# One program for a graph layer and an attention layer: the adjacency streamed by column group through a ring, attention by groups of 64 own queries

## The chip, the cores and the metric

The kernel runs on the 8 cores of one Trainium2 chip. Every core runs the same program on its own arrays, without talking to the others: each computes the whole graph layer (all 2048 tokens) and the attention and feed-forward part for its own 256 tokens, 16 out of each tile of 128. The metric is the time of the slowest core in microseconds, from the first to the last instruction and what the launch adds. TensorE is PE in the tables (PEld is its weight load), VectorE is DVE, ScalarE is ACT, GpSimd is POOL, SyncE is SP; SP issues every DMA in both kernels. "Granted clock" is the share of TensorE's full 2.4 GHz that the chip allows; its two levels are 1.0 and 0.5.

## What is computed

N = 2048 tokens, H = 128 features, 4 heads of D = 32, and 4 query sets ("e") for each head. Biases and the second half are shortened here.

```python
xn = layernorm(x)                                   # 2048 x 128
edge = einsum('ij,ji->i', adj, adj)                 # row sums of adj * adj.T
x = x + concat(xn, adj @ xn, edge) @ weight + bias  # graph layer
sx = layernorm(x) @ hl_w.T + hl_b                   # split in 4 heads
q = sx @ wq (4 per head);  k = sx @ wk;  v = sx @ wv
att = softmax(q @ k.T * D**0.5 + causal)            # for each head and each e
out = att @ v                                       # 4 x 32 features for a head
mixed = sum_e out_e * softmax(out @ gate_w + gate_b)_e
y = layernorm(ffn(layernorm(mixed + sx)))           # block-diagonal 32 x 32 products
x = x + y * softmax(y @ fgate_w)
```

## The kernel before

It is three programs in a row with a barrier between them: `graph`, `attend`, `finish`. Tokens are ordered so that a core's own 16 stand first in each tile of 128 (NT = 16 tiles, in NG = 4 groups of 4 tiles, GW = 512 columns).

`graph`: adj, transposed, comes in as 16 blocks of 1 MB (4 tiles by 512 columns) that all stay in memory (`adj[P, NG, NT, GW]`, 128 KB per partition). y = xn @ W is made first, and `acc[g] += y[c].T @ adj[g, c]` (L661) runs for the four column groups g and sixteen tiles c. The edge term needs each pair of tiles only once: a strip of adj's rows (L325) is multiplied by the block in memory on DVE with a row sum (`edge_product`, L455), and POOL adds the product into `col_sums` (L398) for the other triangle; `col_sums` then goes through one more product into acc (L666). A table of slots (`graph_steps`, with `ARRIVALS` for the DMAs) says where the steps of a group stand: turn, norm, features, keys, queries, values. Keys and queries are held as three parts (high, low, high; 96 rows) so that a fast product keeps its precision; SP lays them out with 12 small DMAs for each group (`place_keys`, L203). Of the first two heads 26 products for the row maximum ("chunks", L197 into banks strip and acc, reduced on DVE at L503) already stand in `graph`.

`attend`: one head after another over all 256 own queries. Keys, queries and probabilities lie where the adjacency was. A chunk multiplies 128 rows (4 e x 32 queries) by up to 512 keys; DVE takes the maximum (L1183), and the negated maximum becomes a further row of the queries, through four DMAs to each head (L210). Scores stand with keys on the partitions (L1094, up to 1024 columns in two banks, masked by L1089), ACT takes the exponential (L1167), POOL adds pairs of tiles (L1238), and PE makes `outT` (L1106) and `sums` (L1116): four products with 32 output columns each, which stand beside each other in the array. The order comes from `plan()`, which puts chunks of the next head where PE would wait.

`finish`: the last head's mixing, two layernorms, the feed-forward products and the output gate for 256 tokens, one dependent instruction after another; two table loads of ACT (L1316, L1327).

```python
def chunk_product(pe, t, bank, h, n):
    b, c, cols = CHUNKS[n]
    block, keys = t["blocks"][:, h, b, :], t["keys"][:, h, GW * c:GW * c + cols]
    diagonal = c == b // 2
    if diagonal:
        pe.matmul(bank[:, cols - QK:cols], t["ident_bf"][:], t["masks_bf"][:, OT:OT + QK], start=True, stop=False, ...)
    return pe.matmul(bank[:, 0:cols], block, keys, start=not diagonal, stop=True, ...)
```

Of the kernel before, what the change touches and what calls it, by code (L numbers as in the profile page):

```python
# [27 lines left out]
QT = OWN // P  # L28
QW = 32
NQ = OWN // QW  # L30
QK = QW * CORES
KR = 3 * D
GNN_EPS = 1e-5
FFN_EPS = 1e-8
NEG = -1e30
BIG = 3e38


PACK = {}
for _name, _n in (("gnn_w", 2 * H), ("gnn_w3", H), ("hl", P), ("k", P), ("v", P), ("k3", KR), ("q3", NE * KR),  # L40
                  ("gate", NH * NE), ("fc1", P), ("fc2", P), ("fgate", NH), ("gate_b", NH * QT * NE), ("fnorm_g", D), ("fnorm_b", D), ("gnn_bias", 1), ("hl_b", 1),
                  ("ln_g_col", 1), ("ln_b_col", 1), ("fnorm_g_col", 1), ("fnorm_b_col", 1), ("fc1_b", 1), ("fc2_b", 1)):
    _start = sum(n for _, n in PACK.values())
    PACK[_name] = (_start, _n)
PACK_W = sum(n for _, n in PACK.values())
PACK_FIRST = PACK["hl"][0]


def build(nc, a, out):
    with ExitStack() as ctx:  # L50
        def sb(name, shape, dt=F32):
            return ctx.enter_context(nc.sbuf_tensor(name, shape, dt))

        arena = -(-nc.sbuf_base // 32) * 32
        group_bytes = 4 * NT * GW
        t = {"adj": sb("adj", [P, NG, NT, GW])}
        t["keys"] = nc.alloc_sbuf_tensor_at("keys", [P, NH, S], F32R, offset=arena)
        t["queries"] = nc.alloc_sbuf_tensor_at("queries", [P, NH, NE, OWN], F32R, offset=arena + group_bytes)  # L60
        t["blocks"] = nc.alloc_sbuf_tensor_at("blocks", [P, NH, NQ, NE * QW], F32R,
                                              offset=arena + group_bytes + 4 * NH * NE * OWN)
        t["probs"] = nc.alloc_sbuf_tensor_at("probs", [P, PROB_RING, NE, OWN], F32, offset=arena + 2 * group_bytes)
        t["pair_probs"] = nc.alloc_sbuf_tensor_at("pair_probs", [P, 2, NE, OWN], F32, offset=arena + 3 * group_bytes)
        t.update({
            "pack": sb("pack", [P, PACK_W]),
            "ident": sb("ident", [P, P]),
            "ident_bf": sb("ident_bf", [P, P], BF16),
            "masks": sb("masks", [P, OT + QK]),
            "masks_bf": sb("masks_bf", [P, OT + QK], BF16),  # L70
            "x1": sb("x1", [P, NT, H]),
            "sxq": sb("sxq", [P, OWN]),
            "v_all": sb("v_all", [P, NT, NH, D]),
            "chunk_max": sb("chunk_max", [P, NH, NQ, NG]),
            "hi_k": sb("hi_k", [P, GW], F32R),
            "lo_k": sb("lo_k", [P, GW], F32R),
        })
        t["w"] = {name: t["pack"][:, s0:s0 + n] for name, (s0, n) in PACK.items()}
        t["keys_in"] = [ctx.enter_context(nc.semaphore(f"keys_in{g}")) for g in range(NG - 1)]
        t["last_keys_in"] = [ctx.enter_context(nc.semaphore(f"last_keys_in{h}")) for h in range(NH)]  # L80

        t["max_row_in"] = [ctx.enter_context(nc.semaphore(f"max_row_in{h}")) for h in range(NH)]
        t["own_rows"] = nc.dram_tensor("own_rows", (OWN, H), F32, kind="Internal").ap()
        t["own_features"] = nc.dram_tensor("own_features", (P, OWN), F32, kind="Internal").ap()
        t["own_out"] = ctx.enter_context(nc.semaphore("own_out"))
        t["x1_own_in"] = ctx.enter_context(nc.semaphore("x1_own_in"))
        graph(nc, a, t)
        t["x1_own"] = sb("x1_own", [P, QT, H])
        t["heads_out"] = sb("heads_out", [P, NH, OWN])
        J = QT * NH  # L90
        t["mix"] = {n: sb(n, shape) for n, shape in (
            ("gate_logit", [P, J, NE]), ("gate_shift", [P, J, NE]), ("gate_exp", [P, J, NE]), ("gate_share", [P, J, NE]),
            ("gate_max", [P, J]), ("gate_sum", [P, J]), ("gate_inv", [P, J]), ("sum1", [P, J]), ("var1", [P, J]),
            ("vare1", [P, J]), ("shared", [P, J, NE, D]), ("mixed", [P, J, D]), ("resid", [P, J, D]),
            ("centred", [P, J, D]), ("square", [P, J, D]), ("feature_rows", [P, J, D]))}
        attend(nc, t)
        finish(nc, t, out)

EDGES = [[(j, h) for h in range(g, NG) for j in range(GT * g, GT * g + GT)] for g in range(NG)]
ALL_EDGES = [e for shell in EDGES for e in shell]
EDGE_END = [sum(len(shell) for shell in EDGES[:g + 1]) for g in range(NG)]

CHUNKS = [(b, c, min(GW, QK * (b + 1) - GW * c)) for m in range(NG) for last in (False, True)
          for b in (2 * m, 2 * m + 1) for c in range(m + 1) if (c == m) == last]
NCH = len(CHUNKS)
NCH_BEFORE = NCH - 2 * NG  # L110

FILL = 6
EARLY = [(0, n) for n in range(FILL)] + [(1, n) for n in range(FILL)] + [(0, n) for n in range(FILL, NCH)]

LATE = [(h, n) for h in range(1, NH) for n in range(NCH) if (h, n) not in EARLY]
EARLY_BANKS = 3

OG = NT // NG * (P // CORES)
BATCHES = [(1, 0, 2 * OG), (2, 2 * OG, OG), (3, 3 * OG, OG)]

PROJECTIONS = [(g, what) for g in range(NG)
               for what in (["norm", "features", "keys", "values"] if g == 0 else
                            ["norm", "features", "keys", 0, 1, 2, 3, "values"] if g < NG - 1 else
                            ["norm", "features", 0, "keys", 1, 2, 3, "values"])]

TAIL = ["norm", "chunk 13", "features", "chunk 14", "chunk 15", 0, "chunk 16", "first keys", "chunk 17", "chunk 18", "keys",
        "chunk 19", "chunk 20", 1, "chunk 21", 2, "chunk 22", 3, "chunk 23", "values", "chunk 24", "chunk 25", "turn"]

TAIL_OF_VECTOR = [step for step in TAIL if step not in ("keys", "values")]
TAIL_OF_VECTOR.insert(TAIL_OF_VECTOR.index("chunk 20") + 1, "keys")
assert len(EARLY) == 26

ARRIVALS = ([("block", rc) for rc in ((0, 0), (1, 0), (2, 0), (3, 0), (0, 1), (1, 1))] +
            [("strips", (0, 0)), ("weights", 0), ("block", (2, 1)),
            ("strips", (0, 1)), ("block", (3, 1)), ("block", (0, 2)), ("strips", (0, 2)), ("block", (0, 3)), ("strips", (0, 3)),  # L140
            ("block", (1, 2)), ("strips", (1, 1)), ("block", (2, 2)), ("strips", (1, 2)), ("block", (3, 2)), ("block", (1, 3)),
            ("strips", (1, 3)), ("block", (2, 3)), ("strips", (2, 2)), ("strips", (2, 3)), ("keys", 0), ("block", (3, 3)),
            ("strips", (3, 3))])
# [1322 lines left out]
```

## Time and profile before

| | us |
|---|---|
| median of 3 runs | 291.17 (289.82 to 293.28) |
| span of the profiled execution, slowest core (core 4) | 292.5 |
| spans of the other cores | 281.8 to 288.1 |
| PE busy in that span | 216.5 (74%) |
| DVE, POOL, ACT busy | 160.2, 94.9, 76.2 |
| bytes over the DMA queues | 34.09 MB |

A busy time is the time in which an engine has at least one instruction in flight. Matmuls overlap, so the mean duration of one (with the way through the array) is longer than the distance from one start to the next. All times below are of core 4 from its first instruction. A float32 matmul stands in the trace as two instructions, one of the three-part products as one.

### The profile page before, as it was taken

What the parts mean: (1) busy time and instruction counts of PE and PEld (TensorE: products, weight loads), DVE (VectorE), ACT (ScalarE), POOL (GpSimd) and SP (SyncE); (2) the same over time, 40 slices, a digit from 0 to 9 for tenths busy, and PEclk for the clock granted to TensorE, in tenths of its full rate; (3) what the DMA queues carried; (4) which work ended last, traced back from release to release, by engine and by line L of the source; (5) the groups of instructions that cost most, each with busy time, mean ns of one, the idle gap of its engine ahead of it and who ended that gap; (6) DMA issues with size and microseconds to landing.
All of it is one profiled execution on the core that took longest, in us unless ns stands there. A gap on an engine that the chain in (4) does not pass through costs nothing. (4 is left out here: it accounts for less than half of the span.)

```text
span 292.5 us, 4015 instructions; the slowest of 8 cores (281.8 to 292.5 us)
## 1 busy us (share of the span) xinstructions
PE 216.5 (74%) x1461; PEld 121.0 (41%) x1461; DVE 160.2 (55%) x389; ACT 76.2 (26%) x146; POOL 94.9 (32%) x82
## 2 busy tenths in 40 slices
PE   0598999305895587599895896999999999894132
PEld 0444544102442233464373464645555556573111
DVE  3820332564834968239448575276686682466543
ACT  2212100000020011341242223533533534650312
POOL 5000226394373617003000000445455456761000
PEclk9999999955999599758757777699999999997555
DMA  6999989979899285791031000340000000000000
GB/s 165 289 329 282 312 209 235 294 132 244 239 312 334 82 211 127 240 219 48 17 92 20 19 0 0 74 98 3 2 0 3 2 0 3 2 3 0 1 2 18
DMA packets 22756, 34.09 MB, mean 117 GB/s; under 512 B 2096, under 2 KB 9392, under 8 KB 22736
## 3 DMA queue, kind: packets, MB, share of 16 engines
q1 hardware_dynamic: 22736, 33.83, 42.1%
q8 instruction: 12, 0.20, 0.3%
q14 instruction: 8, 0.07, 0.1%
HBM read 28.37 MB, written 0.39 MB: 98 GB/s over the span
## 5 line engine op out<-in xcount | busy, mean ns | idle before, releaser
L398 POOL TENSOR_TENSOR col_sums<-col_sums,edge_prod 128x512 f32<-128x512 f32 (+3 forms) x36 | 45.0, 1251 | 88.4 <-DVE edge_parts L455 84.8
L661 PE MATMUL acc<-adj,y 128*128 128x512 f32 x128 | 64.9, 646 | 0.0
L455 DVE CUSTOM_DVE_ANT_0 edge_prod<-edge_prod,adj 128x512 f32<-128x512 f32 (+3 forms) x40 | 36.4, 944 | 42.1 <-DMA edge_prod<-adj_rows 42.1
L1238 POOL TENSOR_TENSOR pair_probs<-probs 128x1024 f32<-128x1024 f32 (+7 forms) x32 | 45.4, 1418 | 37.7 <-PE sums L1116 24.9
L1167 ACT ACTIVATE probs<-scores 128x1024 f32<-128x1024 f32 (+7 forms) x64 | 36.7, 622 | 44.1 <-PE scores L1094 44.1
L1183 DVE TENSOR_REDUCE chunk_max<-chunk 128x1 f32<-128x512 f32 (+1 forms) x54 | 33.9, 640 | 19.7 <-PE chunk L197 19.4
L661 PEld LDWEIGHTS acc<-adj,y 128*128 128x128 f32 x128 | 25.9, 210 | 29.7 <-issue 27.3
L1094 PE MATMUL scores<-queries,keys 128*128 128x512 f32 (+9 forms) x96 | 27.1, 377 | 0.0
L1106 PE MATMUL outT<-probs,v_all 128*32 128x256 f32 (+15 forms) x512 | 23.9, 288 | 1.6 <-ACT probs L1167 1.6
L666 PE MATMUL acc<-col_sums,pack 128*128 128x512 f32 x8 | 7.2, 997 | 23.3 <-POOL col_sums L398 23.3
L197 PE MATMUL chunk<-keys,blocks 128*128 128x512 f32 (+1 forms) x54 | 23.9, 450 | 0.0
L1094 PEld LDWEIGHTS scores<-queries,keys 128*128 128x128 f32 x96 | 16.7, 203 | 0.8
L610 ACT ACTIVATE accT<-acc,pack 128x512 f32<-128x512 f32 x4 | 2.7, 682 | 51.4 <-PE acc L666 51.4
L1106 PEld LDWEIGHTS outT<-probs,v_all 128*32 128x32 f32 x512 | 10.6, 108 | 11.8 <-issue 6.5
L1231 POOL MEMSET probs<- 128x256 f32 x1 | 0.3, 312 | 44.5 <-POOLq L220 44.5
L1116 PE MATMUL sums<-pair_probs,ones 128*32 128x256 f32 (+7 forms) x256 | 14.1, 291 | 0.8 <-POOL pair_probs L1238 0.6
L197 PE MATMUL strip<-keys,blocks 128*128 128x512 f32 (+1 forms) x18 | 9.9, 572 | 3.7 <-DVE chunk_max L503 3.7
L197 PEld LDWEIGHTS chunk<-keys,blocks 128*128 128x128 f32 x54 | 10.7, 200 | 4.7 <-issue 2.1
L503 DVE TENSOR_REDUCE chunk_max<-strip 128x1 f32<-128x512 f32 (+1 forms) x18 | 10.4, 596 | 3.8 <-PE strip L197 3.7
L666 PEld LDWEIGHTS acc<-col_sums,pack 128*128 128x128 f32 x8 | 1.8, 286 | 25.2 <-POOL col_sums L398 25.2
L1089 PE MATMUL scores<-masks_bf,ident_bf 128*128 128x64 bf16 x64 | 8.5, 202 | 4.2 <-DVE ones L1177 2.2
L637 PE MATMUL strip<-ident,xn 128*128 128x128 f32 x16 | 3.2, 336 | 9.2 <-DVE xn L437 9.2
(160 smaller groups left out, 271.4 us busy)
## 6 DMA issues: line engine op xcount, KB each, us to landing
adj<-adj_turned SPq DMA_DIRECT2D x16, 1024.0 KB, 12.1
edge_prod<-adj_rows SPq DMA_DIRECT2D x28, 256.0 KB, 7.8
keys<-hi_k SPq DMA_DIRECT2D x30, 64.0 KB, 2.1
x<-x_tokens SPq DMA_DIRECT2D x4, 256.0 KB, 5.9
keys<-fills SPq DMA_DIRECT2D x1, 1024.0 KB, 9.0
keys<-lo_k SPq DMA_DIRECT2D x15, 64.0 KB, 2.0
edge_prod<-adj_rows SPq DMA_DIRECT2D x4, 192.0 KB, 8.2
pack<-weights SPq DMA_DIRECT2D x1, 622.0 KB, 13.4
```

Of the source, the lines that this page charges most:

```text
L197: return pe.matmul(bank[:, 0:cols], block, keys, start=not diagonal, stop=True, skip_group_check=diagonal)
L398: pool.tensor_tensor(col_sums[:, own], col_sums[:, own], edge_prod[:, u % STRIP_RING, skip:n], ALU.add).then_inc(cols_added, 1)
L455: dve.tensor_tensor_reduce(out=strip, in0=strip, in1=adj[:, h, j, cols], scale=1.0, scalar=0.0, op0=ALU.mult, op1=ALU.add, accum_out=edge_ ...
L503: dve.reduce_max(t["chunk_max"][:, h, b, c:c + 1], early_bank(i)[:, 0:cols], AX).then_inc(chunk_used, 1)
L661: pe.matmul(acc[g][:], y[:, c, :], adj[:, g, c, :], start=False, stop=False)
L666: pe.matmul(acc[g][:], w["gnn_w3"], col_sums[:, group_cols(g)], start=False, stop=True).then_inc(acc_full, 1)
L1094: last = pe.matmul(score_banks(k)[:, b, 0:NE * per].rearrange("p (e q) -> p e q", e=NE), keys[:, h, P * k:P * k + P], queries[:, h, :, q0: ...
L1106: last = pe.matmul(outT[D * e:D * e + D, OT * k:OWN], v_all[:, k, h, :], prob_slot(u)[:, e, :], start=(k == 0), stop=(k == NT - 1))
L1116: last = pe.matmul(sums[D * e:D * e + D, 2 * OT * pair:OWN], ones[:], pair_probs[:, u % 2, e, 0:width(2 * pair)], start=(pair == 0), stop= ...
L1167: act.activation(dst, src, ACT.Exp, scale=SCALE).then_inc(probs_ready, 1)
L1183: dve.reduce_max(chunk_max[:, h, b, c:c + 1], bank[:, 0:cols], AX).then_inc(bank_used, 1)
L1238: pool.tensor_tensor(pair_probs[:, pair % 2, :, 0:n], probs[:, u % PROB_RING, :, 0:n], probs[:, (u + 1) % PROB_RING, :, 0:n], ALU.add).the ...
```

## The change

The three programs become one. What it does:

- adj comes by column group through a ring of 8 blocks of 512 KB (2 tiles by 512 columns, 4 KB in a row for each partition), strips through a ring of 8 (5 before). Each column group's acc ends before the next begins. y and its products are gone: acc takes xn itself, and W is applied to the finished 512 columns (`group`); the edge column sums become four products with one output column (`cols`, L889) and join on DVE.
- Attention goes by group g of 64 own queries (16 in each of 4 tiles): all four heads, keys of groups 0 to g. Group g can start when the graph layer of groups 0 to g is done. Scores come as two matmuls of up to 256 columns into one bank (L972), one exponential of up to 512 elements for two heads, `outT` and `sums` (L985, L994) as four products of up to 256 columns for four heads at once. 80 chunks as before (L946); the negated maximum is put in its row by eight small products and ACT instead of DMAs (`put_max`, L956).
- The chunk banks: one bank (C) for groups 0 and 1, two for group 2, three for group 3, since acc, scores and projections have their own.
- layernorm: Ln and Exp with one refinement step on DVE instead of Sqrt, so ACT loads its tables once; normalisation moves from DVE to ACT (4 instructions a group). Queries of four heads as 8 matmuls from a spread copy (`apart`) instead of 14 groups.
- The closing part runs in two halves of 128 tokens; the first half stands among the work of the later groups.
- The order of each engine's instructions is fixed ahead by `schedule`, from a list of tasks with durations written by hand; PE and the others then wait in that order.

```diff
-LATE = [(h, n) for h in range(1, NH) for n in range(NCH) if (h, n) not in EARLY]
-EARLY_BANKS = 3
+BLOCK_RING, STRIP_RING, PROB_RING = 8, 8, 6
+BLOCK_TILES = 2
+def row_groups(g):
+    return list(range(g, NG)) + list(range(g))
+LOADS = [(g, BLOCK_TILES * b) for g in range(NG) for r in row_groups(g) for b in (2 * r, 2 * r + 1)]
+EDGES = [(g, j) for g, first in LOADS if first // GT >= g for j in range(first, first + BLOCK_TILES)]
+UNITS = [(g, k, hp) for g in range(NG) for k in range(GT * (g + 1)) for hp in range(2)]
+TILES = [(g, k) for g in range(NG) for k in range(GT * (g + 1))]
+CHUNKS = [(g, h, half, c) for g in range(NG) for h in range(NH) for half in range(2) for c in range(g + 1)]
+CHUNK_RINGS = (("C",), ("C",), ("C", "A0"), ("C", "A0", "A1"))
...
-                pe.matmul(acc[g][:], y[:, c, :], adj[:, g, c, :], start=False, stop=False)
+                    for j in range(BLOCK_TILES):
+                        last = pe.matmul(bank[:], xn[:, first + j, :], blocks[:, n % BLOCK_RING, j, :],
+                                         start=i == 0 and j == 0, stop=i == BLOCKS - 1 and j == BLOCK_TILES - 1)
...
+                elif kind == "stack":
+                    g = name[1]
+                    sp.wait_ge(s["lo_k"], nth("lo_k", g))
+                    for n in range(NH):
+                        for r, part in enumerate((hi_k, lo_k, hi_k)):
+                            sp.dma_start(keys[D * r:D * r + D, n, group_cols(g)].bitcast(F32), ...)
...
+                    for h in (2 * hp, 2 * hp + 1):
+                        last = pe.matmul(bank[:, EQ * (h % 2) + q0:EQ * (h % 2) + EQ], keys[0:KR + 1, h, P * k:P * k + P],
+                                         queries[0:KR + 1, g, h].rearrange("r i e q -> r (i e q)")[:, q0:EQ], ...)
...
+                    for h in range(NH):
+                        last = pe.matmul(banks["O"][D * h:D * h + D, q0:EQ], v_all[:, k, h, :], prob_view(t)[:, h], ...)
```

How it stands on the engines. First PE, around the last of the acc products. Before (L661 is acc, L197 a chunk with its mask L195, L637 to L707 the projections of group 2, L666 the column sums of the last group; `attend` begins some 50 rows further down):

```order
L661 MATMUL acc<-adj,y 128x512
L637 MATMUL misc<-ident,xn 128x128 x4
L695 MATMUL acc<-xnT,pack 128x512
L698 MATMUL misc<-sxT,pack 128x512
L197 MATMUL acc<-keys,blocks 128x512
L661 MATMUL acc<-adj,y 128x512
L707 MATMUL acc<-sxq,pack 96x64 x4
L707 MATMUL misc<-sxq,pack 96x64 x4
L197 MATMUL strip<-keys,blocks 128x512
```

In the changed kernel the same place, with the last acc products (L881) first; L905, L912, L917 and L923 are group 2's projections, L944 and L946 the last chunks of group 0, L956 puts its maximum in its row. Group 0's first scores come 6 rows further down:

```order
L881 MATMUL bank_A<-blocks,xn 128x512 x2
L905 MATMUL bank_M<-ident,xn 128x128 x4
L944 MATMUL bank_C<-masks_bf,ident_bf 128x256
L946 MATMUL bank_C<-keys,queries 128x256
L912 MATMUL bank_M<-xn2T,pack 128x512
L944 MATMUL bank_C<-masks_bf,ident_bf 128x256
L946 MATMUL bank_C<-keys,queries 128x512
L917 MATMUL bank_M<-sxT,pack 128x512
L956 MATMUL bank_C<-ident,neg_max 1x128 x4
L923 MATMUL bank_M<-apart,pack 96x8x16 x4
L956 MATMUL bank_C<-ident,neg_max 1x128 x4
L923 MATMUL bank_M<-apart,pack 96x8x16 x4
```

In both kernels nearly all of attention stands behind the last acc product: before, 3 of the 80 chunks are ahead of it, now 6, and no scores in either. What has moved are the projections: before, those of groups 0 and 1 and the start of group 2 are ahead, now those of groups 0 and 1.

Then SP. Before, where the first keys are laid out (strips are L325, L331 fills rows with ones, keys L203; one block, L347, is still to come behind the 12 key DMAs):

```order
L325 DMA edge_prod<-adj_rows 128x128
L325 DMA edge_prod<-adj_rows 128x512 x4
L331 DMA keys<-fills 32x32x256
L203 DMA keys<-hi_k 32x512
L203 DMA keys<-lo_k 32x512
L203 DMA keys<-hi_k 32x512 x2
```

In the changed kernel (strips L427, blocks L419, own rows of x1 L441, keys L434; 12 blocks are still to come behind these rows):

```order
L427 DMA strips<-adj_rows 128x512
L441 DMA x_own<-x 16x128 x4
L427 DMA strips<-adj_rows 128x512 x3
L419 DMA blocks<-adj_turned 128x1024
L427 DMA strips<-adj_rows 128x512
L419 DMA blocks<-adj_turned 128x1024
L427 DMA strips<-adj_rows 128x512
L419 DMA blocks<-adj_turned 128x1024
L434 DMA keys<-hi_k 32x512
L434 DMA keys<-lo_k 32x512
```

The small DMAs of groups 0 and 1 (12 for keys, 4 for own rows each) now stand in the middle of the stream, and everything behind them in SP's queue waits until that group's x1 or lo_k is ready.

Last, chunks back to back on PE. Before, in `graph` (L197, mask L195), round the three banks strip0, strip1 and acc1:

```order
L195 MATMUL strip<-masks_bf,ident_bf 128x256
L197 MATMUL strip<-keys,blocks 128x512
L197 MATMUL acc<-keys,blocks 128x512
L197 MATMUL strip<-keys,blocks 128x512
L195 MATMUL strip<-masks_bf,ident_bf 128x256
L197 MATMUL strip<-keys,blocks 128x256
```

In the changed kernel, chunks of group 1 (L946, mask L944), all in the one bank C:

```order
L932 MATMUL bank_M<-pack,sxT 128x128 x4
L946 MATMUL bank_C<-keys,queries 128x512
L944 MATMUL bank_C<-masks_bf,ident_bf 128x256
L946 MATMUL bank_C<-keys,queries 128x512 x2
L944 MATMUL bank_C<-masks_bf,ident_bf 128x256
L946 MATMUL bank_C<-keys,queries 128x256
L946 MATMUL bank_C<-keys,queries 128x512
L944 MATMUL bank_C<-masks_bf,ident_bf 128x256
L946 MATMUL bank_C<-keys,queries 128x512
```

Each of these products now waits for DVE's maximum of the one before it.

## Rows read from the trace of the kernel before

**Rows 1.** Stretches: each engine's busy us (instructions), PEclk, DMA share, GB/s.

```profile
0.00:9.00 9.00, 0.00 (x0) 0.00 (x0) 3.99 (x23) 1.69 (x3) 4.17 (x13) 1.00 0.70 182
9.00:56.00 47.00, 41.17 (x120) 20.84 (x120) 15.37 (x53) 5.51 (x11) 8.71 (x8) 1.00 0.95 277
56.00:73.00 17.00, 3.76 (x5) 1.70 (x6) 10.93 (x21) 0.69 (x1) 11.88 (x9) 0.60 0.84 208
73.00:121.00 48.00, 34.22 (x95) 15.31 (x94) 31.04 (x82) 5.85 (x12) 22.02 (x18) 0.92 0.75 216
121.00:189.00 68.00, 57.12 (x222) 36.35 (x224) 38.10 (x91) 22.45 (x44) 5.10 (x5) 0.68 0.28 67
189.00:264.00 75.00, 72.29 (x974) 42.35 (x966) 46.45 (x78) 33.28 (x60) 42.47 (x30) 1.00 0.05 12
264.00:292.50 28.50, 7.89 (x58) 4.43 (x52) 14.35 (x44) 6.68 (x16) 0.56 (x2) 0.55 0.02 5
```

**Rows 2.** Waits, longest in total: us, times, longest us.

```profile
POOL col_sums L398 <- DVE edge_parts L455: 84.8, 13, 29.6
...
DVE edge_prod L455 <- DMA edge_prod<-adj_rows: 42.1, 13, 13.4
...
PE acc L666 <- POOL col_sums L398: 23.3, 3, 15.4
```

**Rows 3.** Timeline of all engines: the last acc products.

```profile
143.08 1.58 PE L661 MATMUL acc<-adj,y 128*128 128x512 f32 x2
```

**Rows 4.** The page's costliest groups: busy us, mean ns of one, idle before.

```profile
L661 PE MATMUL acc<-adj,y 128*128 128x512 f32 x128 | 64.9, 646 | 0.0
...
L1094 PE MATMUL scores<-queries,keys 128*128 128x512 f32 (+9 forms) x96 | 27.1, 377 | 0.0
L1106 PE MATMUL outT<-probs,v_all 128*32 128x256 f32 (+15 forms) x512 | 23.9, 288 | 1.6 <-ACT probs L1167 1.6
...
L197 PE MATMUL chunk<-keys,blocks 128*128 128x512 f32 (+1 forms) x54 | 23.9, 450 | 0.0
...
L1116 PE MATMUL sums<-pair_probs,ones 128*32 128x256 f32 (+7 forms) x256 | 14.1, 291 | 0.8 <-POOL pair_probs L1238 0.6
```

**Rows 5.** Timeline of SP: one set of key DMAs without traffic beside it.

```profile
182.88 0.52 SPq L203 DMA_DIRECT2D keys<-hi_k  x1
...
187.24 0.59 SPq L203 DMA_DIRECT2D keys<-lo_k  x1
```

**Rows 6.** Timeline of PE from 20 to 40 us: start, us, what.

```profile
28.18 0.60 PE L637 MATMUL strip<-ident,xn 128*128 128x128 f32 x4
29.46 1.16 PE L650 MATMUL misc<-pack,xnT 128*128 128x128 f32 x8 [0.69 <-ACT xnT L551]
30.46 7.03 PE L661 MATMUL acc<-adj,y 128*128 128x512 f32 x16
37.33 1.02 PE L658 MATMUL acc<-xnT,pack 128*128 128x512 f32 x2
```

**Rows 7.** Timeline of all engines from 210 to 212.2 us, attention.

```profile
210.15 0.64 PE L1106 MATMUL outT<-probs,v_all 128*32 128x256 f32 x8
210.72 0.10 PEld L195 LDWEIGHTS chunk<-masks_bf,ident_bf 128*128 128x128 bf16 x1 [0.41 <-DVE chunk_max L1183]
...
211.16 0.61 PE L1106 MATMUL outT<-probs,v_all 128*32 128x240 f32 x8
211.27 0.69 DVE L1183 TENSOR_REDUCE chunk_max<-chunk 128x1 f32<-128x512 f32 x1 [0.97 <-PE chunk L197]
...
211.71 0.50 PE L197 MATMUL chunk<-keys,blocks 128*128 128x512 f32 x1
```

**Rows 8.** The chain that ended last: its first, one inner and its last piece.

```profile
269.23 0.99 PE bank L910 x4
...
284.92 1.28 ACT L1327
...
289.81 0.42 DVE result L1383
```

More of the change, by code:

```diff
@@ L45 @@
 PACK_W = sum(n for _, n in PACK.values())
 PACK_FIRST = PACK["hl"][0]
-def build(nc, a, out):
[L50 to L97, printed above, removed]
@@ L101 @@
[L101 to L113, printed above, removed]
@@ L128 @@
[L128 to L143, printed above, removed]
@@ new lines, with bank_users, schedule @@
+HOP = 0.1
+def bank_users(todo):
+    claims, gives = {}, {}
+    for name, (_, _, _, claim, free, _, _) in todo.items():
+        if claim:
+            claims.setdefault(claim, []).append(name)
+        if free:
+            gives.setdefault(free, []).append(name)
+    return {bank: list(zip(claims[bank], gives[bank], strict=True)) for bank in claims}
+def schedule(todo, users):
+    order = {on: [] for on in ("PE", "ACT", "DVE", "POOL", "SP")}
+    clock = dict.fromkeys(order, 0.0)
+    end = {}
+    given = {one[0]: before[1] for of_bank in users.values() for before, one in zip(of_bank, of_bank[1:])}
+    left = dict(todo)
+    while left:
+        best = None
+        for name, (on, us, after, claim, free, lag, rank) in left.items():
+            start = clock[on]
+            for a in after + ([given[name]] if name in given else []):
+                if a not in end:
+                    break
+                start = max(start, end[a] - (todo[a][5] if on == "SP" and todo[a][0] == on else 0.0))
+            else:
+                if best is None or (start, rank) < best[0]:
+                    best = (start, rank), name
+        (start, _), name = best
+        on, us, _, _, _, lag, _ = left.pop(name)
+        order[on].append(name)
+        clock[on] = start + us
+        end[name] = clock[on] + HOP + lag
+    return order, end
@@ new lines, in build @@
+        for t in fin:
+            t["foutT"], t["scaled"], t["gated"] = t["hidden"], t["mixed"], t["resid"]
+            t["result"] = t["square"]
+        banks = {n: ctx.enter_context(nc.psum_tensor(f"bank_{n}", [P, GW], F32))
+                 for n in ("A0", "A1", "M0", "M1", "S0", "S1", "O", "C")}
+        s = {kind: sem(f"{kind}_done") for kind in dict.fromkeys(name[0] for name in TODO) if kind not in
+             ("x", "gnn_w", "rest_w", "block", "strip", "stack", "own", "store")}
+        x_in = [sem(f"x_in{g}") for g in range(NG)]
```

1851 lines of the change are left out of this document (830 added, 1021 removed), and 3 rows, old and new, of the table names.

## Prediction

> **What bounds the kernel now.** I read the stretches first, because a share of the whole span hides that the kernel has phases. In [rows 1] the first is a stream: from 9 to 56 us the DMA engines are 95% busy at 277 GB/s, and PE has 41 of 47 us. From 56 to 73 PE has 3.8 of 17 us and the DMA rate is down to 208 GB/s; from 73 to 121 it is 216. From 121 to 189 almost nothing is streamed, PE has 57 of 68 us and its granted clock is 0.68. From 189 to 264 it is attention: PE busy 72 of 75 us at clock 1.00, DVE 46, ACT 33, POOL 42. The last 28.5 us hold 7.9 us of PE work. So it is bound by the stream first, then by chains through a slow PE, then by PE, then by one chain of small instructions.
>
> The waits say what held the stream back. In [rows 2] POOL waits 84.8 us for DVE's edge products, DVE waits 42.1 us for strips, and PE waits 23.3 us for POOL's column sums: each transfer waits for a buffer, the buffer for POOL, POOL for DVE, DVE for the transfer. PE has no way round, since the column sums go into acc. The last acc product is over at 144.7 us [rows 3], some 35 us after the stream has thinned out, so the whole rest takes 292.5 - 144.7 = 148 us. The groups by line [rows 4] tell which PE work is large: acc 64.9, scores 27.1, chunks 23.9 in attention, outT 23.9, sums 14.1.
>
> **The change, part one: the stream.** Ahead of the last adj block SP now issues x (1 MiB), weights and masks (1), 32 blocks of 0.5 (16), 40 strips (8.5) and two sets of keys (1.5): 28 MiB = 29.3 MB. At the 277 GB/s of 9 to 56 us [rows 1] that is 106 us, from about 1 us on. The set of keys costs SP queue time: eleven of the twelve start within 187.2 - 182.9 us plus 0.6, so a set holds SP for 5 to 8 us [rows 5], and it waits for DVE's lo_k; eight blocks ahead (4 MB, 15 us) cover most of it. I take 5 us of stalls in all. DVE has 40 us of edge products and POOL 45 of sums against 107, so the strips themselves don't hold it back if they come in order. PE in the stream: acc steps by 7.03 / 16 = 0.44 us [rows 6], 128 of them make 56 us; 19 small tasks of about 1 us or less (turns 0.60, eight matmuls of 128 columns 1.0 from start to start, 29.46 to 30.46) and 6 chunks make 25 more. 81 us of work fits in 107. So the last acc product ends at 107 + 5 + 2 = 114, call it 115, instead of 144.7. Bounds: at 300 GB/s without a stall 103; at the 216 GB/s of 73 to 121 [rows 1] 143.
>
> Here a rule speaks against the change. The row with traffic in 1 MiB and 256 KiB DMAs shows 277 GB/s; the blocks now come as 512 KiB. The Trainium skill (DMA: Bandwidth & Descriptors, Bandwidth) advises DMAs of at least 1 MiB for three quarters of the peak. By that the stream would be slower than I say; no row here parts the two sizes, and most of the strips were 256 KiB in the row already. The sum goes by the row.
>
> **Part two: PE behind the stream.** Both orders put almost all of attention behind the last acc. The price comes from 189 to 264 us [rows 1]: 75 us for 54 chunks, all scores, outT and sums.
> - 74 chunks instead of 54: a masked one of 512 steps by 211.16 - 210.72 = 0.44 us [rows 7], 20 of them +9.
> - outT and sums: the columns are the same (34,816), but 40 + 20 groups of eight instructions instead of 64 + 32. A group of 256 columns steps by 210.72 - 210.15 = 0.57 us [rows 7]; its columns at acc's rate are 0.44, so 0.13 is fixed, and 36 fewer give -5.
> - scores: the same columns in 160 matmuls instead of 96, 32 masks instead of 64. Between nothing (weights load behind the columns) and 64 x 0.2 us; I take +3, since loads overlap in the rows.
> - the first half's closing products: +4. The negated maximum by PE: 8 tasks of 1 us, +8.
> - projections of groups 2 and 3, by the steps of [rows 6]: 13.
> Sum 75 + 9 - 5 + 3 + 4 + 8 + 13 = 107 us at full clock.
>
> **Part three: what PE waits for there.** With one bank a chunk's cycle is product 0.50, maximum 0.69, two hand-overs of 0.05: 1.3 us against 0.44 [rows 7]. Where chunks stand back to back (about ten times) that is 9 us; the maximum's way (DVE, PE, ACT, PE) for four groups 6; waits of a fixed order 3: 18. After the last sums come masked_out, the reciprocal and heads_out: 4. DVE is not the bound: 36 of its 46 us are maxima, and these stay; POOL's pairs are 45 us over a longer stretch. ACT's normalisations (32 small instructions) and the 4 refinement steps on DVE lie beside PE work.
>
> The clock: from 121 to 189, with projections and chunks in small pieces, it was 0.68, and it fell after PE had stood idle or near idle (56 to 73: 0.60); in dense attention it was 1.00 [rows 1]. The first 40 us behind the stream are of the first kind; with half of some 30 us of PE work scaling, 0.68 costs 15 x 0.47 = 7. I add 1 for the stream, 8 in all. Beside this stands the Trainium skill (TensorE: Matmul & The Clock Gate, HAM oscillation): short bursts between waits make the gate close again and again. The row agrees in kind; by the rule the loss would spread to all of attention, which is the first rival.
>
> **Part four: the tail.** From the first closing product to the last addition it was 269.2 to 290.2 us = 21, and 2.3 for the store [rows 8]. A table load of 1.28 is gone from it, products and vector work have half the width (-2), refinement adds little: 20.
>
> **Sum.** 115 + 107 + 18 + 4 + 8 + 20 = 272 us against the profile's 292.5. That execution is 1.3 us above the median of 291.17, so the forecast for the median is 271 us. In short: 30 us come from a stream that no longer waits for the column sums on PE and has no second program behind it, and 9 are given back, since chunks ping-pong and the closing part still stands at the end.
>
> **The rivals.**
> 1. *Slower: the low clock reaches into attention.* Scores of 256 columns and single-bank chunks leave the array more idle than the rows of 189 to 264, where it stayed at 1.00. About two thirds of the 107 us scale with the clock (0.44 of 0.57, [rows 7]): 71. At 0.68 over all of it that is 33 instead of 8: 296. At the tail's 0.55 [rows 1] 58 instead of 8: 321. It decides from a mean clock of about 0.73 behind the stream (26 instead of 8: 289). For it: 0.68 over 68 us with PE 84% busy. Against: most of this work is of the same kinds as in the stretch at 1.00.
> 2. *No change: PE has the same work, and its order is fixed.* The order is laid out with durations written by hand; each late result stops the whole PE queue, behind it scores that could run. 15 to 20 us more of such waits: 286 to 291.
> 3. *Slower: the stream falls to 216 GB/s*, by small DMAs (the page's rule would make it so) or because SP stands before keys and x_own with blocks behind it. Then the last acc is at 143 instead of 115: 299.
> 4. *Faster yet:* 300 GB/s without stalls (103), full clock (-8), 12 instead of 18 of waits: 103 + 107 + 12 + 4 + 20 = 246; half of these gains gives about 258.
>
> **How the numbers follow.** The forecast with 257 to 284: 0.45. Rival 4 (below 257): 0.13. Rival 2 (284 to 294): 0.18. Rival 1: 0.18. Rival 3: 0.06. The range reaches from 252 (most of rival 4) to 302 (rival 1 at 0.68 and rival 3), and leaves some 0.1 above and 0.06 below. A measurement of this kernel tells about 1% from no change, 288.3 to 294.1. Faster: 0.45 + 0.13 + 0.09 of rival 2 and a little of 1 = 0.69; within 1%: 0.09; slower: 0.22.
>
> **What would show it.** In the profile after: blocks landing until 107 to 115 us with the DMA share near 0.95 and no gap like 56 to 73; the last L881 at about 115; PE at least 90% busy from 150 us to the last sums, at clock 1.00; L946 waiting for DVE's maximum about 10 us in all; 20 us from the first of the second half's closing products (L1005) to the end. Wrong would be: SP waiting long on lo_k, x1 or add_col; PEclk below 0.75 from 130 us on (rival 1); PE waiting for exp, sums or max_row for tens of us at full clock (rival 2); a mean rate in the stream below 230 GB/s (rival 3).

## The result and the profile after

The changed kernel takes 295.72 us (median of 6, 292.54 to 297.86), the kernel before 290.50 us in the same runs. The ratio is 1.021, with a 95% interval of 1.014 to 1.029: it is slower by 1.4 to 2.9%. Ratios in this document are taken over executions in which neither die ran at a lower clock than the other, or over all medians where that is said; the medians are over all executions. The forecast was 271 us and faster. The time lies inside the range of 252 to 302, and on the other side of "no change" from what I said.

The profiled execution (294.51 us, span 292.6) is read on its slowest core. First the page: span, busy time of PE, and from its 40 slices PE, the granted clock and the DMA share.

```profile
span 292.6 us, 3921 instructions; the slowest of 8 cores (281.6 to 292.6 us)
...
PE 223.3 (76%) x1260; PEld 125.9 (43%) x1260; DVE 150.0 (51%) x400; ACT 94.4 (32%) x212; POOL 97.3 (33%) x77
...
PE   0599957579839994989895799999799989884331
...
PEclk9999999966957996999958557999955978998555
DMA  6999998686498838203004000000000000000000
```

The total of PE work has hardly grown (216.5 us of busy time before, 223.3 now), so the loss isn't in its amount. Then the stretches, cut just behind the last acc product (it ends at 123.6) and the last sums (267.0). The columns are those of [rows 1]: first the changed kernel, then the kernel before from the end of its last acc product (144.7) to its first closing product (269.2). Its last sums end at 266.6, and PE stands idle for the 2.6 us between.

```profile
0.00:124.20 124.20, 91.53 (x306) 47.99 (x306) 58.48 (x202) 30.97 (x75) 58.75 (x57) 0.89 0.77 237
124.20:267.10 142.90, 125.34 (x933) 73.19 (x932) 78.77 (x157) 60.10 (x127) 38.54 (x20) 0.83 0.05 13
267.10:292.60 25.50, 6.43 (x22) 4.68 (x22) 12.70 (x42) 3.32 (x11) 0.00 (x0) 0.52 0.01 4
```

```profile
144.70:269.20 124.50, 109.05 (x1162) 67.31 (x1162) 76.24 (x141) 49.27 (x93) 45.70 (x33) 0.88 0.08 20
```

The stream part gave most of what was forecast: its last product is over 21.1 us earlier than in [rows 3] (forecast: 30). But from there to the last sums it takes 143.4 us (267.0 - 123.6) instead of 121.9 (266.6 - 144.7), 21.5 longer, and the rest 25.6 instead of 25.9. So 21.1 us were won and 21.5 lost in the pair of profiled executions. The other 5 us lie between executions: the span of before, 292.5, is 2.0 above the median time of all its runs, and the span after, 292.6, is 3.1 below its own median (the time of that execution is 1.9 above its span, the median another 1.2).

Two places stand out. The first is SP's queue in the stream (start, duration, what):

```profile
62.16 0.33 SPq L419 DMA_DIRECT2D blocks<-adj_turned  x1
69.73 0.51 SPq L434 DMA_DIRECT2D keys<-hi_k  x1
...
77.06 0.57 SPq L434 DMA_DIRECT2D keys<-hi_k  x1
77.67 0.56 SPq L427 DMA_DIRECT2D strips<-adj_rows  x1
78.34 0.40 SPq L419 DMA_DIRECT2D blocks<-adj_turned  x1
```

No block is issued for 16 us: SP waits for lo_k until 69.7 and then issues twelve DMAs. The same comes again from 99.8 to 110.4. Its three longest waits up to 124 us, and PE's longest (us, times, longest):

```profile
SPq L418 <- DVE edge_parts L548: 25.0, 10, 4.3
SPq L434 <- DVE lo_k L574: 9.5, 2, 7.2
SPq L441 <- DVE mean_var L514: 6.7, 3, 4.1
```

```profile
PE bank_A L881 <- DMA blocks<-adj_turned: 25.7, 10, 9.2
```

The first line is SP waiting for a place in the ring of blocks that an edge product on VectorE still reads. 15.6 of its 25.0 us lie before 56 us, where the DMA engines are 92% busy all the same, and 9.0 between 80 and 100 us.

The second place is behind the stream. Two chunks of group 1 on PE, and the two stretches around them:

```profile
156.20 0.28 PE L944 MATMUL bank_C<-masks_bf,ident_bf 128*128 128x256 bf16 x1 [0.79 <-DVE chunk_max L586]
156.24 0.47 PE L946 MATMUL bank_C<-keys,queries 96*128 96x512 f32 x1
157.49 0.50 PE L946 MATMUL bank_C<-keys,queries 96*128 96x512 f32 x1 [0.78 <-DVE chunk_max L586]
```

```profile
150.00:167.00 17.00, 11.57 (x53) 6.93 (x51) 7.30 (x13) 2.97 (x5) 0.00 (x0) 0.70 0.20 48
167.00:189.00 22.00, 22.00 (x148) 13.12 (x147) 12.73 (x21) 8.56 (x16) 6.55 (x3) 0.72 0.00 1
```

With one bank a chunk takes 1.28 us, of which PE stands 0.79. That wait was in my sum. What was too small in it is the second row: PE waits no more, it is busy for all of 22 us, and yet it runs at a mean clock of 0.72, because the clock had fallen in the stretch with the gaps (that the gaps did it is tested in e4 and e5). A second low stretch (0.60 from 213 to 230) follows the closing part of the first tokens, in which PE has 13.2 of 16 us and at last waits 2.1 us for VectorE. What the low clock (1.2 GHz) costs is read from pieces of the chain that ended last: a group of eight outT products and a pair of scores, at the low level and at full clock (start, us).

```profile
218.17 1.01 PE bank_O L985 x8
...
239.50 0.73 PE bank_S L972 x2
...
247.60 0.57 PE bank_O L985 x8
248.16 0.45 PE bank_S L972 x2
```

Of 1.01 us 0.44 are lost, of 0.73 0.28: some 0.4 us in each low us. A mean clock of 0.83 over 142.9 us is 2 x 0.17 x 142.9 = 49 us at the low level, which cost about 19 us by this estimate. Run e12, with the same PE instructions, bears it out over the whole stretch: between the same two events, at a mean clock of 0.96, PE is busy 109.6 us instead of 125.3, 15.7 less for 39 low us fewer.

```profile
124.50:244.10 119.60, 109.60 (x938) 65.95 (x936) 79.23 (x156) 60.31 (x128) 38.73 (x20) 0.96 0.07 15
```

The kernel before had its attention from 190 to 250 us at 1.00 on all eight cores.

### The profile page after: what moved, and what is told of

Same layout as the page of the kernel before. It is cut to its first block, busy times and chain, and to the rows that moved or that the text cites. A ratio compares the mean times of both kernels' runs of the same rounds, so it can differ in the third digit from the quotient of the medians.

```text
span 292.6 us, 3921 instructions; the slowest of 8 cores (281.6 to 292.6 us)
## 1 busy us (share of the span) xinstructions
PE 223.3 (76%) x1260; PEld 125.9 (43%) x1260; DVE 150.0 (51%) x400; ACT 94.4 (32%) x212; POOL 97.3 (33%) x77
## 4 chain that ended last, share of the span: by engine, by line
PE 52%; DMA 15%; DVE 13%; SPq 9%; ACT 6%; issue 4%; POOLq 0%; ACTq 0%; DVEq 0%
PE bank_A L881 11%; DMA blocks<-adj_turned 10%; PE bank_O L985 7%; PE bank_S L972 7%; DMA strips<-adj_rows 5%; SPq L434 5%; DVE chunk_max L586 4%; PE bank_C L946 4%; PE bank_A L946 3%; PE bank_O L994 3%; PE bank_C L956 2%; PE bank_M L917 2%; PE bank_M L912 2%; SPq L419 2%; ACT probs L810 2%
## 5 line engine op out<-in xcount | busy, mean ns | idle before, releaser
L881 PE MATMUL bank_A<-blocks,xn 128*128 128x512 f32 x128 | 68.6, 670 | 29.4 <-DMA blocks<-adj_turned 25.7
L498 POOL TENSOR_TENSOR probs<-probs 128x1024 f32<-128x1024 f32 (+2 forms) x20 | 38.5, 1927 | 114.8 <-ACT probs L810 110.2
L489 POOL TENSOR_TENSOR col_sums<-col_sums,strips 128x512 f32<-128x512 f32 (+3 forms) x36 | 42.8, 1189 | 52.3 <-DVE edge_parts L548 50.5
L810 ACT ACTIVATE probs<-bank_S 128x512 f32<-128x512 f32 (+3 forms) x80 | 40.4, 531 | 44.5 <-PE bank_S L972 43.8
L881 PEld LDWEIGHTS bank_A<-blocks,xn 128*128 128x128 f32 x128 | 25.4, 214 | 57.9 <-issue 35.9
L548 DVE CUSTOM_DVE_ANT_0 strips<-strips,blocks 128x512 f32<-128x512 f32 (+3 forms) x40 | 28.7, 729 | 31.7 <-DMA strips<-adj_rows 31.6
L586 DVE TENSOR_REDUCE chunk_max<-bank_C 128x1 f32<-128x512 f32 (+1 forms) x47 | 28.6, 609 | 30.4 <-PE bank_C L946 30.2
L972 PE MATMUL bank_S<-queries,keys 97*128 97x256 f32 (+3 forms) x160 | 37.6, 333 | 0.3 <-ACT probs L810 0.3
L972 PEld LDWEIGHTS bank_S<-queries,keys 97*128 97x128 f32 x160 | 29.8, 222 | 10.0 <-ACT probs L810 4.3
L985 PE MATMUL bank_O<-probs,v_all 128*32 128x256 f32 (+3 forms) x320 | 27.3, 408 | 5.1 <-ACT probs L810 4.4
L586 DVE TENSOR_REDUCE chunk_max<-bank_A 128x1 f32<-128x512 f32 (+1 forms) x33 | 21.5, 670 | 8.6 <-PE bank_A L946 8.3
L946 PE MATMUL bank_C<-keys,queries 96*128 96x512 f32 (+1 forms) x47 | 23.9, 508 | 1.3 <-DVE chunk_max L586 1.3
L946 PE MATMUL bank_A<-keys,queries 96*128 96x512 f32 (+1 forms) x33 | 17.6, 533 | 0.6 <-DVE chunk_max L586 0.5
L709 ACT ACTIVATE xn<-x,shift,rstd 128x128 f32<-128x128 f32 x32 | 13.2, 482 | 4.7 <-DVE shift L533 4.4
L946 PEld LDWEIGHTS bank_C<-keys,queries 96*128 96x128 f32 x47 | 10.6, 226 | 8.1 <-DVE chunk_max L586 5.1
L994 PE MATMUL bank_O<-probs,ones 128*32 128x256 f32 (+1 forms) x160 | 13.7, 417 | 0.4 <-POOL probs L498 0.4
L985 PEld LDWEIGHTS bank_O<-probs,v_all 128*32 128x32 f32 x320 | 8.0, 115 | 13.2 <-issue 11.5
L944 PE MATMUL bank_C<-masks_bf,ident_bf 128*128 128x256 bf16 x23 | 7.2, 315 | 4.2 <-DVE chunk_max L586 2.9
```

Source lines behind the costliest of these rows:

```text
L489: pool.tensor_tensor(col_sums[:, g % 2, first:GW], col_sums[:, g % 2, first:GW], strips[:, u % STRIP_RING, first:GW], ALU.add).then_inc(s[ ...
L498: pool.tensor_tensor(total, total, more, ALU.add).then_inc(s["add_pair"], 1)
L548: dve.tensor_tensor_reduce(out=strip, in0=strip, in1=blocks[:, n % BLOCK_RING, j % BLOCK_TILES, cols], scale=1.0, scalar=0.0, op0=ALU.mult ...
L586: dve.reduce_max(chunk_max[:, g, 2 * h + half, c:c + 1], bank_of("chunk", i)[:, 0:cols], AX).then_inc(s["cmax"], 1)
L709: last = act.activation(dst[:, j, :], x1[:, GT * g + j, :], ACT.Identity, bias=shift[:, event, j:j + 1], scale=rstd[:, event, j:j + 1])
L810: act.activation(prob_view(t, hp), unit_view(bank_of("scores", i), g, k), ACT.Exp, scale=SCALE).then_inc(s["exp"], 1)
```

## The experiments

Theory G: gaps in PE's work make the clock fall, and the low clock behind a gap costs more than the gap. Theory S: SP stands in front of key and own-row copies with the stream behind it. The rivals: W, only the waits themselves cost; C (named in e1 and e2), the clock behind the stream sets the time and an earlier end of the stream gives nothing; F, the order was laid out with wrong prices. One caution holds for most runs: a changed task or bank makes the planner lay the order out again. In e5, e9, e10 and e11 the order is that of their base, and only instructions are added.

| run | edit | median us | ratio to before (95%) | last acc, last sums end (profiled core) |
|---|---|---|---|---|
| the change | | 295.7 | 1.021 (1.014 to 1.029) | 124, 267 |
| e1 | keys of groups 0, 1 from ScalarE | 290.5 | 1.003 (0.997 to 1.008) | 114, 262 |
| e2 | e1, own rows behind the stream | 284.9 | 0.979 (0.970 to 0.987) | 115, 256 |
| e3 | first closing part late | 289.1 | 0.992 (0.987 to 0.996) | 129, 265 |
| e4 | one more chunk bank for groups 1, 2 | 283.6 | 0.976 (0.964 to 0.989) | 124, 256 |
| e5 | 20 products added in gaps | 287.8 | 0.991 (0.986 to 0.996) | 128, 261 |
| e6 | e2 + e3 + e4 | 269.4 | 0.928 (0.921 to 0.935) | 116, 241 |
| e7 | e6 without e3 | 281.5 | 0.972 (0.962 to 0.983) | 118, 256 |
| e8 | two prices put right | 298.4 | medians: 1.026 | 136, 264 |
| e9 | e7 + 16 products added | 279.2 | medians: 0.957 | 113, 250 |
| e10 | e6 + the same 16 | 272.8 | 0.938 (0.927 to 0.949) | 117, 246 |
| e11 | e6 + one pause of PE | 275.7 | 0.940 (0.925 to 0.955) | 119, 251 |
| e12 | e3 + e4 | 272.7 | 0.938 (0.926 to 0.951) | 124, 244 |

The runs were made on several occasions, with the kernel before between 290.5 and 291.7 us each time, so their medians can be compared to within about 1 us beside their own spread.

**e1, the keys' DMAs off SP.**

```diff
-        add(("stack", g), "SP", 1.5, [("lo_k", g)], lag=2.5, rank=0)
+        on, us, at = ("ACT", 7.2, [("lo_k", g), ("v", g)]) if g < 2 else ("SP", 1.5, [("lo_k", g)])
+        add(("stack", g), on, us, at, lag=2.5, rank=0)
```

> The copies of the keys of groups 0 and 1 (24 DMAs) are issued by ScalarE instead of SP; the planner lays the order out again with 7.2 us for them. Theory S (SP stands in front of them with adj blocks behind): in the changed kernel SP waited 9.5 us for lo_k and took 14.6 us to issue the 24, and PE waited 25.7 us for blocks. Then the last acc product ends at 112 to 115 us instead of 124, and the time falls by 6 to 10 us against the changed kernel, to about 287. Theory C (the clock behind the stream sets the time): the stream ends earlier, but the 168 us behind it grow by about as much, and the time stays within 3 us of 295.7.

290.5 us, 5.2 less, with the last acc product over at 114.5 instead of 123.6. That is Theory S for the stream, but the end moved by just over half as much: less than S's 6 to 10 us, more than C's 3. In this run SP waits 20.2 us for x1 with the own-row copies, but 13.7 of them lie behind the last block. Inside the stream it is 6.5, as in the changed kernel (6.7).

**e2, the own rows as well.**

```diff
-        add(("own", g), "SP", 0.2, [("x1", g)], lag=2.0, rank=0.2)
+        add(("own", g), "SP", 0.2, [("x1", g), ("block", len(LOADS) - 1)], lag=2.0, rank=0.2)
```

> As e1, and the 16 copies of own rows of x1 (four after each group) are issued behind the last adj block. In the changed kernel SP waited 6.7 us for x1 inside the stream and took 7.2 us to issue twelve of them. Theory S: the last acc product at 107 to 112 us, another 3 to 4 us less than e1, about 283. Theory C: the last acc product earlier as well, the time within 3 us of e1. If SP is not the limit (blocks wait for buffers anyway), the last acc product stays where it is in e1.

284.9 us, not far from the 283 of Theory S, but for another reason than S gave. The last acc product is at 115 us as in e1, not at 107 to 112, which is the third outcome that I had named: SP's wait for x1 inside the stream is gone, and its wait for VectorE's edge products has grown from 31.0 to 39.9 us. The gain lies behind the stream, where the mean clock of the slowest core is 0.87 instead of 0.84 and the time from the last acc product to the last sums 141.4 us instead of 148.0. With one profiled execution each and an order laid out anew, what raised the clock isn't settled. The stream itself ends where I had forecast it, and PE is busy 89 of its first 116 us.

**e3, the closing part late.**

```diff
-        line("logits", "PE", 0.8, ("heads", HG * f + HG - 1), claim=x)
+        line("logits", "PE", 0.8, ("heads", HG * f + HG - 1), ("row_max", NG - 1, 1), claim=x)
```

> The changed kernel with the closing part of the first 128 own tokens held back until the last row maxima are done. In the changed kernel VectorE works 15 us on it between 197 and 213 us, among the maxima for which chunk products wait (PE has 13.2 of 16 us there, and its clock falls to 0.60 in the 17 us after). Theory G (gaps in PE's work lower the clock, and the low clock costs more than the gaps): the stretch from 197 to 230 shortens by 5 to 8 us, and the time falls to about 290. Theory W (only the waits count): 3 us less at most. If neither matters, no difference.

289.1 us, 6.7 less, though its stream ended 5 us later. The low stretch of 14 us near 210 became one of 7 to 11 us near 230. This is above what Theory W allows (3 us), though the order was laid out again.

**e4, one more bank.**

```diff
-CHUNK_RINGS = (("C",), ("C",), ("C", "A0"), ("C", "A0", "A1"))
+CHUNK_RINGS = (("C",), ("C", "A0"), ("C", "A0", "A1"), ("C", "A0", "A1"))
```

> The changed kernel with one more PSUM bank for the chunks of groups 1 and 2: C and A0 instead of C for group 1, C, A0 and A1 instead of C and A0 for group 2. In the changed kernel PE has 11.6 of 17 us between 150 and 167, one chunk after another through one bank, and the clock was 0.70 there and 0.72 in the 22 us behind, in which PE was busy all the time. Theory G: the gaps of 5 us go, and so do 5 to 8 us of low clock: 10 us less, about 286. Theory W (only the waits count): 4 us less, about 292. Theory F (a fixed order only moves its waits): no difference.

283.6 us, 12.1 less, by one line. The stretches of its slowest core:

```profile
150.00:167.00 17.00, 16.07 (x123) 10.43 (x122) 12.59 (x23) 8.13 (x14) 3.65 (x2) 1.00 0.20 47
167.00:189.00 22.00, 21.57 (x196) 13.93 (x196) 18.91 (x38) 9.21 (x19) 6.97 (x5) 1.00 0.00 1
...
213.00:230.00 17.00, 16.27 (x95) 7.46 (x95) 5.02 (x9) 6.81 (x13) 7.07 (x3) 0.50 0.02 5
230.00:244.00 14.00, 13.30 (x80) 5.97 (x76) 0.00 (x0) 5.16 (x9) 5.08 (x3) 0.50 0.00 1
```

From 150 to 189 the clock is full, and in 22 us as busy as before PE finishes 196 products instead of 148. Against that, a new stretch at 0.50 stands behind it, with PE 95% busy: once the clock was low, this work didn't by itself bring it back in these 31 us.

**e5, more work in the gaps.** This run parts G from W, since nothing is taken away and the order stays.

```diff
                               ).then_inc(s["chunk"], 1)
+                    if 14 <= i < 24:
+                        pe.wait_ge(s["nbr"], nth("nbr", 2))
+                        for _ in range(2):
+                            pe.matmul(banks["A0"][:], queries[...], keys[...], start=True, stop=True)
```

> The changed kernel with more work and nothing taken away: behind each of the last ten chunk products of group 1, PE multiplies keys by queries twice more (512 columns, about 0.22 us each at full clock) into bank A0, which nobody reads then. Nine of these chunks go one after another through bank C, each 1.28 us after the one before it, of which PE waits 0.79 for VectorE's maximum; 0.44 us of added products lie in that wait. The output doesn't change. Theory G (what costs is the low clock that such gaps bring on: all cores were low from about 155 to 177 us): with the gaps half filled the clock stays at full longer, and the time falls by 3 to 8 us, though PE has 4.4 us more to do. Theory W (only waits count): no change, or 1 to 4 us more.

287.8 us, 7.9 less than the change, with 20 products of 512 columns more (nine of ten executions lie between 285.5 and 289.4, the tenth at 300.3; those of the change between 292.5 and 297.9). Core 5 from 157 to 175 us, in the changed kernel and in e5:

```profile
core 5: us, PE busy (x) PEld busy (x) DVE busy (x) ACT busy (x) POOL busy (x), PEclk, DMA share, GB/s
157.00:175.00 18.00, 16.54 (x80) 9.67 (x80) 6.84 (x12) 5.41 (x10) 2.36 (x1) 0.53 0.00 1
```

```profile
core 5: us, PE busy (x) PEld busy (x) DVE busy (x) ACT busy (x) POOL busy (x), PEclk, DMA share, GB/s
157.00:175.00 18.00, 16.19 (x122) 9.46 (x124) 10.83 (x20) 7.27 (x13) 4.75 (x2) 1.00 0.03 8
```

In the changed kernel seven of the eight cores stand at 0.50 to 0.56 there, one at 0.81; in e5 all eight at 1.00. Theory W allowed no gain at all and falls as the only cause.

**e6, the three together.** Its edits are those of e1 to e4.

> e2, e3 and e4 together: keys of groups 0 and 1 from ScalarE's queue, the copies of own rows behind the stream, the first closing part behind the last row maxima, one more bank for the chunks of groups 1 and 2. Against the changed kernel (295.7) these took 10.8, 6.7 and 12.1 us alone. If they are separate causes they add to 29.6: 266. If the clock goes to its low level somewhere else once a gap is gone, as in e4 (0.50 from 213 to 244), they give 275 to 280. If they are one cause, 283.

269.4 us, 7.2% below the kernel before: nearly the 266 of causes that add. Its page (span, PE, clock):

```profile
span 266.7 us, 3921 instructions; the slowest of 8 cores (258.1 to 266.7 us)
...
PE   0679976948899489969997979999999798884131
...
PEclk9999995996699959995999999999999869996555
```

**e7, e6 without the late closing part.**

> e6 without the late closing part. If the closing part among the maxima costs as much here as it did alone, 6 to 7 us more than e6. In e4, where VectorE had more room, the clock fell at 210 us, where group 2's narrow diagonal products, eight row-maximum products and three closing products of 128 columns stood together: if that is where the low clock starts, e6 loses 5 to 10 us less there than e7. If the closing part only mattered through the chunk maxima that a second bank now covers, e6 and e7 are the same.

281.5 us: the late closing part is worth 12 us here, twice what it was alone, and more than any of the three outcomes named. The cores show where the time goes. Core 0 and core 6 of the same execution, from 217 to 240 us:

```profile
core 0: us, PE busy (x) PEld busy (x) DVE busy (x) ACT busy (x) POOL busy (x), PEclk, DMA share, GB/s
217.00:240.00 23.00, 16.74 (x183) 9.45 (x179) 2.80 (x4) 9.58 (x20) 11.22 (x6) 0.95 0.01 2
...
core 6: us, PE busy (x) PEld busy (x) DVE busy (x) ACT busy (x) POOL busy (x), PEclk, DMA share, GB/s
217.00:240.00 23.00, 21.95 (x129) 9.78 (x126) 1.68 (x3) 8.03 (x14) 10.37 (x5) 0.50 0.02 4
```

All eight fell between 199 and 210 us. Four came back after 6 to 10 us and ended at 261.5 to 266.7 us. The other four stayed low to the end, with PE about 95% busy until shortly before their last sums, and ended at 270.3 to 281.5. They run the same program, and the time is that of the slowest. What makes the clock fall at this place is open. On core 6 PE is busy 14.8 of the 16 us from 197 to 213, and no wait before the fall is longer than 0.42 us: gaps like those at 156 us aren't there. Narrow scores, row-maximum products and closing products stand together here.

**e8, right prices.**

```diff
-        add(("stack", g), "SP", 1.5, ...
-        add(("own", g), "SP", 0.2, ...
+        add(("stack", g), "SP", 7.2, ...
+        add(("own", g), "SP", 2.4, ...
```

> The changed kernel with two numbers of the planner put right: 7.2 us instead of 1.5 for the twelve key DMAs, 2.4 instead of 0.2 for the four copies of own rows, all of them still on SP. Only the order changes. Theory F (the order was laid for a stream that the chip doesn't have, and a right one gives the loss back): 3 to 8 us less. Theory S (the DMAs cost SP's time wherever they stand): within 2 us of 295.7, and the last acc product at 120 us or later.

298.4 us (291.5 to 299.9, which overlaps with the change), and the last acc product at 136. The 3 to 8 us of Theory F didn't come, so it falls for these two prices: told what the DMAs cost, the planner makes room for them and ends the stream still later.

**e9 and e10, products added in the corner of group 2.**

```diff
+                    if g == 2 and k >= GT * g:
+                        for _ in range(2):
+                            pe.matmul(bank[:], keys[...], keys[...], start=True, stop=True)
```

> e7 (281.5) with more work and nothing taken away: ahead of each of the eight scores units of group 2's own four key tiles PE writes two products of 512 columns (about 0.22 us each at full clock) into the score bank that it has just claimed, and the scores then overwrite them. The output doesn't change. In e7 every core's clock fell between 199 and 210 us, where these narrow units stand; on four cores it rose again after 6 to 10 us, on the other four it stayed low to the end, 70 us. Theory G: with 3.5 us of dense columns there the clock stays full, no core runs low for 70 us, and the time falls by 8 to 13 us, to about 270. Theory W (only waits and work count): 2 to 4 us more than e7.

> e6 (269.4) with the same sixteen added products as e9. In e6 every core was low for 6 to 10 us between 200 and 218. Theory G: those go, which gives back about 3 us at a price of 3.5: within 2 us of e6. Theory W: 3.5 us more.

e9: 279.2 us, 2.3 less than e7 where I expected 8 to 13, inside the spread of the two (272.2 to 281.2 and 277.6 to 283.3). In the profiled execution no core was low for 70 us, and five had no low stretch near 210 at all. But one was low for 30 us, and the slowest core sets the time: the clock changed as Theory G said on most cores, the time did not. e10: 272.8 us, 3.4 more than e6, which is what W says, and Theory G misses here. The low stretches near 210 stayed. In e6 PE waits there three times for exp and once for inv_sums between 206 and 211 us, 1.8 us in all, behind the units to which I had added the products, so that these didn't fill the waits. Whether filling them would have helped wasn't run.

**e11, a pause put in.** Seven memsets on GpSimd, for which one scores unit of group 2 waits.

```diff
+                    if i == 28:
+                        pe.wait_ge(paused, 1)
```

> e6 with PE made to stand still once: ahead of the fifth scores unit of group 2 (about 165 to 180 us, all cores at full clock there in e6) it waits for seven memsets of GpSimd of 0.49 us, about 4 us in all with the hand-over. Theory W: 4 us more at most, less where the wait lies beside others, 272 to 273. Theory G: the clock falls behind the pause and stays low for 7 us or more at 0.42 us lost in each: 3 to 10 us more on top of the pause, 276 to 283.

The pause on core 1 (timeline of PE), and that core before and behind it:

```profile
181.90 0.39 PE L957 MATMUL bank_A<-keys,queries 96*128 96x512 f32 x1
185.59 0.77 PE L985 MATMUL bank_S<-queries,keys 97*128 97x256 f32 x2 [3.30 <-POOL strips L504]
```

```profile
165.00:174.00 9.00, 8.84 (x87) 5.22 (x80) 6.15 (x12) 3.72 (x8) 4.19 (x2) 1.00 0.00 1
...
185.00:205.00 20.00, 19.22 (x135) 11.47 (x136) 11.96 (x21) 7.44 (x13) 8.88 (x5) 0.77 0.00 1
```

275.7 us: 6.3 more than e6 for a pause of 3.3, and the ranges don't touch (273.6 to 278.3 and 268.1 to 270.4). The clock fell behind it on every core, for 7 to 10 us, in a place where e6 was at 1.00 on all eight. The size lies above W's 272 to 273 and just below G's 276 to 283; all cores recovered.

**e12, the queues left as they were.**

> e6 with the key DMAs and the copies of own rows back on SP inside the stream: e3 and e4 together. If the causes add, 295.7 - 12.1 - 6.7 = 277, with the last acc product at 124 instead of 115. If the end of the stream only matters through what PE can do meanwhile, 270 to 273.

272.7 us with the last acc product at 124: the second of the two outcomes, not the 277 of causes that add. With banks and closing part mended, freeing SP's queue is worth 3.3 us instead of the 10.8 it was worth alone, and of the 8 us by which it ends the stream earlier 3 are left at the last sums. So the end of the stream wasn't the main cause. The two edits of e12 alone take 23 us off the change.

## Why the prediction was wrong

By its own terms, against the profiled execution:

- **The stream: 115 forecast, 123.6 measured.** The sum 107 + 5 + 2 failed in the 5. I had seen that a set of keys holds SP for 5 to 8 us [rows 5] and let eight blocks in flight cover it, but I didn't count the waits in front (9.5 for lo_k, 6.7 for x1), nor the own-row copies, 7.2 us of issuing, nor the ring of blocks waiting for VectorE's edge products (25.0, of which 9.0 between 80 and 100 us). e1 and e2 put the end at the forecast 115, and in e2 that last wait takes over what the first two leave. Rival 3 doesn't hold as I put it: from 9 to 56 us the rate was 298 GB/s against 277 in [rows 1], with blocks of 512 KiB. Its other half, SP standing before keys and x_own, came in part: 227, 224 and 194 GB/s in the stretches 56 to 73, 73 to 100 and 100 to 121 us. The Trainium skill (DMA: Bandwidth & Descriptors, Bandwidth) advises DMAs of at least 1 MiB for three quarters of the peak. Halving the block to 512 KiB shows no loss in this trace.
- **PE's work, 107, and its waits, 18.** From the last acc product to the last sums PE was idle 142.9 - 125.3 = 17.6 us. Its 125.3 busy us less the 19 of low clock are 106. Both terms came out. The split of the 125.3 hangs on the 0.4 us for each low us; e12, with 109.6 busy and some 10 low us, gives 106 as well.
- **The clock: 8 forecast, about 19 measured behind the stream.** This is the larger of the two misses. Neither alone would have taken the whole gain: with only the stream late it is 281, with only the clock 283. I charged 0.68 to the first 40 us only, on the ground that most of the later work is of the same kinds as in the stretch at 1.00 of [rows 1]. The kinds are the same, but between 150 and 190 us kind of work isn't what decided. The gaps decided, those of single-bank chunks at 156 us: e5 shows it by filling them in an unchanged order, e11 by making one, and e4 agrees by taking them away. For the second low stretch, from 213 us, it is less sure. e3, and e6 against e7, show that the place of the closing part costs time; that it does so by the gaps is argued, since in e7 the clock fell at 210 us with hardly a gap, and e9 and e10 didn't bring the time back. The Trainium skill (TensorE: Matmul & The Clock Gate, HAM oscillation) says that bursts between waits close the gate again and again. The trace agrees in kind, with four falls between 146 and 249 us in the PEclk row above, and I gave it too little weight. Rival 1 had this mechanism; I put its turning point at a mean clock of 0.73 with everything else as forecast. At 0.83 it cost 19 us, where its formula (71 us divided by the clock) gives 15, and with a stream 9 us late that was enough.
- **The tail: 4 + 20 forecast, 25.5 measured.** Of the gains that I put there little was seen: from the first closing product to the end it is 292.6 - 270.1 = 22.5 us, against 23.3 before and 20 forecast. The 4 us ahead of it were 3.1.
- Sum: 9 + 11 + 1.5 is the 21 us between 272 and 292.6, to rounding. That the time still lies in the stated range says nothing for the argument: the range reached across "no change". Rival 2, that a fixed order lengthens PE's waits by 15 to 20 us, didn't come: the waits were as forecast.

Two thirds of the expected gain were there (21.1 of 30 us at the last acc product) and were given back later, as a longer stretch of work at a lower clock.

## What to carry to other kernels

When work is cut finer and interleaved, price each new wait of PE twice: its own length, and the time at low clock behind it, at some 0.4 us for each low us of such work. A second bank for whatever ping-pongs between PE and another engine, and a small serial part kept away from dense ones, were worth 23 us here, more than a stream that ends 21 us sooner. And a queue that carries the stream should carry nothing that waits for a result; a better price for it in the planner doesn't help.

## What was unexpected of the hardware

- Adding 20 matmuls of 512 columns made the program 7.9 us faster (e5).
- A low stretch can last very differently on equal cores. In e7 four cores stayed at 0.50 for about 70 us, to their end, the first 35 to 45 of them with PE about 95% busy, while four others with the same instructions were back after 6 to 10.
- A single pause in dense work (3.3 us on core 1) was followed by 7 to 10 us of low clock on all eight cores (e11).
- The spans of the eight cores go with this. Over the 48 spans of the changed kernel's six executions it is 2.0 us less for each 0.01 of mean clock (correlation -0.89); core 3 of the profiled one, 292.3 us at 0.852 beside 292.6 at 0.830 on core 7, shows that it isn't all.
